# Phase ends without a wait for the last store, absent units passed by, and fewer clock-keeping products

### Which function is being tuned?

```python
# layer 0, for x and encoder states ctx, both (16, 256, 512); 16 heads of 32
x = x + attention(split(ln(x) @ w_qkv + b_qkv), self_mask) @ w_ao + b_ao
x = x + attention(ln(x) @ w_q + b_q, ctx @ w_kv + b_kv, cross_mask) @ w_co + b_co
x = x + gelu(ln(x) @ w1 + b1) @ w2 + b2            # 512 -> 2048 -> 512
# layer 1, 32 heads of 16
xa = ln(x); sx = shift(xa, state1) - xa
t = tanh((xa + sx * maa_x) @ maa_w1)               # five groups of 32
xw, xk, xv, xr, xg = [xa + sx * (maa_j + t_j @ maa_w2_j) for j in "wkvrg"]
w = exp(-exp(time_decay + tanh(xw @ decay_w1) @ decay_w2))
r, k, v, g = xr @ Wr.T, xk @ Wk.T, xv @ Wv.T, silu(xg @ Wg.T)
for l in range(256):                               # per head, a 16 x 16 state s
    a = k_l[:, None] * v_l[None, :]
    y_l = r_l @ (faaaa * a + s); s = a + w_l[:, None] * s
x = x + (group_norm(y) * g) @ Wo.T
xc = ln(x); sxc = shift(xc, state0) - xc
x = x + sigmoid((xc + sxc * fmaa_r) @ fWr.T) * (relu((xc + sxc * fmaa_k) @ fWk.T) ** 2 @ fWv.T)
```

### What does the change do?

The waits for the last store at the end of phases a and b are taken out. These two stores count on semaphores of their own, which the next phase waits for before it overwrites the buffer (phase b, at piece 7 of its weights) or before it loads from the tensor (phase c, first body). The buffer that is stored from is now one tile, x_out, shared by all three phases. Phase b's staging buffers change places so that this one is used last. In phase c, body -2 passes by all units ahead of xaT0: each engine counts them once at the start. ScalarE's wait for the memsets moves to its first write of tT. Three constants lie in a slab of S. KEEP has 57 products in place of 106.

```diff
--- before.py
+++ after.py
@@ -158,7 +158,7 @@
             return ctx.enter_context(nc.semaphore(tag + name))
         x_in = w["x_in"]
-        xb = sb("xb", P, TC, C)
+        xb = w["x_out"]
         lnT = sb("lnT", P, KC, T)
         ln_parts = split("ln", P, KC, T)
         enc = sb("enc", P, TC, C)
@@ -368,7 +368,8 @@
                 def store(k, phase):
                     sp.wait_ge(out_ready, k + 1)
                     dst = x2_d[k] if phase == SELF else x3_d[k - B]
-                    sp.dma_start(dst, xb[:, :, :]).then_inc(out_stored, 16)
+                    done = dsem["x3_stored"] if isinstance(k, int) and k == 2 * B - 1 else out_stored
+                    sp.dma_start(dst, xb[:, :, :]).then_inc(done, 16)
                 def load_half(name, i):
@@ -430,7 +431,6 @@
                 store(2 * B - 2, CROSS)
                 load_xb(2 * B - 1, CROSS)
                 store(2 * B - 1, CROSS)
-                sp.wait_ge(out_stored, (2 * B + 1) * 16)
             @block.gpsimd
             def _(pool):
@@ -784,7 +784,7 @@
         x_in = w["x_in"]
         xb = sb("xb", P, TC, C)
-        x4 = sb("x4", P, TC, C)
+        x4 = w["x_out"]
         shared = sb("shared", P, 6, C * TC)
         lnT = shared[:, 0, :].rearrange("p (c n) -> p c n", c=KC)
@@ -827,7 +827,7 @@
             if i in W1:
                 return shared[:, 1 + i, :]
-            return [flat_parts(x4), flat_parts(xb), flat_parts(x_in), shared[:, 0, :]][i % 4]
+            return [flat_parts(xb), flat_parts(x_in), shared[:, 0, :], flat_parts(x4)][i % 4]
         def first(it):
             return isinstance(it, int) and it == 0
@@ -842,10 +842,12 @@
                 sp.sem_inc(x4_stored, 16)
                 sp.sem_inc(x_loaded, 16)
                 for i, (src, _) in enumerate(pieces):
+                    if i == KC + 1:
+                        sp.wait_ge(filled, units.filled(0, "lnT1"))
                     if i == KC + 2:
-                        sp.wait_ge(filled, units.filled(0, "lnT1"))
+                        sp.wait_ge(ln_split, 2)
                     if i == KC + 3:
-                        sp.wait_ge(ln_split, 2)
+                        sp.wait_ge(dsem["x3_stored"], 16)
                     if i >= KC + 4:
                         sp.wait_ge(weight_split, i - 3)
                     dst = stage(i)
@@ -864,8 +866,7 @@
                 sp.wait_ge(filled, units.filled(B - 1, "lnT1"))
                 sp.dma_start(x_in[:, :, :], x4_d[0]).then_inc(dsem["x_next"], 16)
                 sp.wait_ge(x4_ready, B)
-                sp.dma_start(x4_d[B - 1], x4[:, :, :]).then_inc(x4_stored, 16)
-                sp.wait_ge(x4_stored, (B + 1) * 16)
+                sp.dma_start(x4_d[B - 1], x4[:, :, :]).then_inc(dsem["x4_stored"], 16)
             @block.gpsimd
             def _(pool):
@@ -1111,7 +1112,7 @@
     LN1_AT = {"ln1_stats": 5, "ln1_root": 5, "ln1_norm": 6}
     RK_0 = 8
-    KEEP = {-2: {14: 4}, -1: {2: 14, 6: 6, 8: 5}, B: {1: 8, 4: 20, 5: 8, 8: 16, 11: 20}}
+    KEEP = {-2: {14: 3}, -1: {2: 3, 6: 3, 8: 2}, B: {1: 5, 4: 14, 5: 5, 8: 10, 11: 12}}
     ADD_XA_0 = (2, 2, 6, 7, 12)
     PART_OF.update({n + i: "back" for n in ("y", "zT", "o", "xcT", "kk", "rr", "kv") for i in "01"})
@@ -1167,7 +1168,7 @@
         S = sb("S", P, 4, KC, T)
         b0, b1, b2 = sb("b0", P, KC, T), sb("b1", P, KC, T), sb("b2", P, KC, T)
-        x5 = sb("x5", P, TC, C)
+        x5 = w["x_out"]
         state0 = sb("state0", P, KC)
         xcT = sb("xcT", P, KC, T + 1)
@@ -1188,9 +1189,9 @@
         spread = sb("spread", P, PLACES, P, dtype=F32R)
         gather = sb("gather", P, 56)
         same_u = sb("same_u", P, KC, P)
-        same_in = sb("same_in", P, P)
-        centre = sb("centre", P, P)
-        perm = sb("perm", P, 2, P)
+
+        same_in, centre = S[:, 3, 0, 0:P], S[:, 3, 0, P:2 * P]
+        perm = S[:, 3, 1, :].rearrange("p (a n) -> p a n", a=2)
         centred = sb("centred", P, 2, P)
         mix2 = sb("mix2", P, 3, C)
         w = {**w, **{n: sb(n, P, *shape) for n, shape in WEIGHTS_C.items() if n != "decay_w2"}}
@@ -1260,6 +1261,12 @@
         def before(k, start):
             return isinstance(k, int) and k < start
+
+        PASSED_BY = [n for n, _, _ in units.uses[:units.at["xaT0"]]]
+
+        def passed_by(k, name):
+            return isinstance(k, int) and k == -2 and name in PASSED_BY
+
         def last(k):
             return isinstance(k, int) and k == B
@@ -1331,6 +1338,8 @@
                                  vlow[0:64, :, :].rearrange("p c n -> p (c n)")).then_inc(v_stacked, 16)
                 def body(k, parts, par):
+                    if first(k):
+                        sp.wait_ge(dsem["x4_stored"], 16)
                     if "back" in parts:
                         sp.wait_ge(out_stored, 16 * k)
                         sp.dma_start(x5[:, :, :], x_d[k - 1]).then_inc(x5_loaded, 16)
@@ -1454,8 +1463,7 @@
             @block.scalar
             def _(act):
-                act.wait_ge(zeros_ready, 1)
-                act.sem_inc(emptied["act"], units.per["act"])
+                act.sem_inc(emptied["act"], units.per["act"] + len([n for n in PASSED_BY if reader_of(n) == "act"]))
                 def constants():
@@ -1530,6 +1538,8 @@
                             nc.scalar.copy(xaT[:, :, 0], state1[:, :])
                         affine(k, name, xaT, 1, "rln1_w", "rln1_b").then_inc(done, 1)
                     elif what == "t":
+                        if before(k, -1):
+                            act.wait_ge(zeros_ready, 1)
                         for j, n in enumerate("wkvrg"):
                             row, place = MIX_AT[n]
                             op = nc.scalar.activation(tT[row:row + DM, place, :], channels(k, name)[DM * j % P:DM * j % P + DM, DM * j // P, :],
@@ -1592,6 +1602,8 @@
                 def take(k, names, parts, par):
                     for name in names:
+                        if passed_by(k, name):
+                            continue
                         if part_of(name) in parts:
                             move(k, name, par)
                         elif reader_of(name) == "act":
@@ -1635,7 +1647,7 @@
             @block.vector
             def _(dve):
-                dve.sem_inc(emptied["dve"], units.per["dve"])
+                dve.sem_inc(emptied["dve"], units.per["dve"] + len([n for n in PASSED_BY if reader_of(n) == "dve"]))
                 def bias_rows(names, count):
                     dve.wait_ge(bias_filled, count)
@@ -1717,7 +1729,7 @@
                 def take(k, names, parts, par):
                     for name in names:
-                        if reader_of(name) == "dve":
+                        if reader_of(name) == "dve" and not passed_by(k, name):
                             if part_of(name) in parts:
                                 read(k, name, par)
                             else:
@@ -1826,6 +1838,8 @@
             @block.tensor
             def _(pe):
+                pe.sem_inc(filled, len(PASSED_BY))
+
                 def bias_rows(names):
                     for name in names:
@@ -2046,7 +2062,9 @@
         w = {"ident": sb("ident", P, P), "cols": sb("cols", P, NCOL), "neghalf": sb("neghalf", P, TC)}
         w["x_in"] = sb("x_in", P, TC, C)
-        dsem = {n: ctx.enter_context(nc.semaphore("loaded_" + n)) for n in ("ident", "cols", "x_next")}
+
+        w["x_out"] = sb("x_out", P, TC, C)
+        dsem = {n: ctx.enter_context(nc.semaphore("loaded_" + n)) for n in ("ident", "cols", "x_next", "x3_stored", "x4_stored")}
         d["x2"] = nc.dram_tensor("x2", (B, T, C), F32, kind="Internal").ap()
         d["x3"] = nc.dram_tensor("x3", (B, T, C), F32, kind="Internal").ap()
         d["x4"] = nc.dram_tensor("x4", (B, T, C), F32, kind="Internal").ap()
```

### Where does the old version spend its time?

How to read it: one execution, slowest core, us unless ns; L and a number is a source line. 1 busy time by engine, 2 the same in 40 slices (tenths; PEclk the granted TensorE clock), 3 DMA queues, 4 the chain that set the end, 5 groups by cost and what they waited for, 6 DMA issues and landing times. The chain is left out here.

```text
span 4055.9 us, 71591 instructions
## 1 busy us (share of the span) xinstructions
PE 3700.1 (91%) x21878; PEld 2832.9 (70%) x21878; DVE 2966.5 (73%) x6738; ACT 2033.8 (50%) x5166; POOL 1832.0 (45%) x1256
## 2 busy tenths in 40 slices
PE   7999999899999979999999879999999999999977
PEld 6777777777777768999999745656565656565545
DVE  6787778888888866566555467778777778777773
ACT  5777777777777766555545313323333333233321
POOL 5444444644444430000000056666666666666661
PEclk9999999999999989999999989999999999999989
DMA  5344434544444432100001200000000000000000
GB/s 150 94 111 107 108 93 111 155 118 118 109 121 127 122 98 87 47 31 31 31 31 47 108 23 14 25 25 24 25 24 25 24 20 24 22 24 24 19 19 16
DMA packets 143811, 256.61 MB, mean 63 GB/s; under 512 B 24384, under 2 KB 29248, under 8 KB 142624
## 3 DMA queue, kind: packets, MB, share of 16 engines
q1 hardware_dynamic: 143648, 254.48, 22.8%
HBM read 107.61 MB, written 33.55 MB: 35 GB/s over the span
## 5 line engine op out<-in xcount | busy, mean ns | idle before, releaser
L463 POOL TENSOR_TENSOR a_prob<-a_prob,a_rsums 128x512 f32<-128x512 f32 x512 | 542.4, 1061 | 778.6 <-DVE a_rsums L645 778.4
L1433 POOL TENSOR_TENSOR c_S<-c_S,c_rT 128x1024 f32<-128x1024 f32 x256 | 604.0, 2360 | 336.8 <-DVE c_S L1782 336.7
L535 ACT ACTIVATE a_prob<-a_t,a_tmin 128x256 f32<-128x256 f32 x1024 | 512.6, 501 | 362.4 <-DVE a_tmin L638 361.4
L1782 DVE TENSOR_TENSOR_SCAN c_S<-c_wT,c_vb 128x512 f32<-128x512 f32 x512 | 625.1, 1221 | 44.7 <-issue 2.3
L1777 DVE TENSOR_TENSOR c_vb<-c_kT,c_vb 128x510 f32<-128x510 f32 x512 | 351.3, 686 | 303.9 <-PE c_vb L1994 298.4
L634 DVE SCALAR_TENSOR_TENSOR a_ps_s<-a_ps_s,a_mask 128x512 f32<-128x512 f32 x512 | 357.2, 698 | 170.5 <-PE a_ps_s L741 100.2
L638 DVE CUSTOM_DVE_ANT_0 a_t<-a_ps_s,a_mneg 128x256 f32<-128x256 f32 x1024 | 394.1, 422 | 60.2 <-issue 0.7
L751 PE MATMUL a_ps_t<-w_ident,a_prob 128*128 128x128 f32 x2048 | 320.3, 279 | 34.3 <-ACT a_probT L545 22.7
L1994 PE MATMUL c_vb<-c_vhl,c_spread 128*128 128x512 f32 x512 | 295.9, 588 | 58.5 <-DVE c_S L1782 33.8
L741 PE MATMUL a_ps_s<-a_stack 96*128 96x256 f32 x1024 | 228.5, 305 | 82.3 <-DMA a_stack<-a_parts_qk 64.0
L545 ACT COPY a_probT<-a_ps_t 128x512 f32<-128x512 f32 x512 | 288.6, 564 | 1.6 <-PE a_ps_t L751 1.6
(11 more groups left out here) (257 smaller groups left out, 10095.7 us busy)
## 6 DMA issues: line engine op xcount, KB each, us to landing
a_stack<-a_parts_qk SPq DMA_DIRECT2D x768, 128.0 KB, 2.4
w_x_in<-x SPq DMA_DIRECT2D x48, 512.0 KB, 4.0
x<-a_xb SPq DMA_DIRECT2D x32, 512.0 KB, 2.8
w_x_in<-in_x SPq DMA_DIRECT2D x16, 512.0 KB, 3.6
a_xb<-in_x SPq DMA_DIRECT2D x16, 512.0 KB, 3.5
a_enc<-in_ctx SPq DMA_DIRECT2D x16, 512.0 KB, 4.5
a_xb<-x SPq DMA_DIRECT2D x16, 512.0 KB, 3.6
b_xb<-x SPq DMA_DIRECT2D x16, 512.0 KB, 4.2
```

The source lines that it names most:

```text
L463: nc.gpsimd.tensor_tensor(prob[:, h % 4, :, :], prob[:, h % 4, :, :], rsums[:, h, :].unsqueeze(2).to_broadcast([P, TC, T]), ALU.mult).then ...
L535: op = nc.scalar.activation(prob[:, n % 4, tc, :], t[:, n % 2, tc, :], ACT.Exp, bias=tmin[:, n, tc:tc + 1], scale=-1.0, accum_out=psums[:, ...
L1433: nc.gpsimd.tensor_tensor(S[:, n % 4, :, :], S[:, n % 4, :, :], rT[:, par, :, :], ALU.mult).then_inc(z_ready, 1)
L1782: nc.vector.tensor_tensor_scan(flat(pair(S[:, n % 4, :, :], i)), flat(pair(wT[:, par, :, :], i)), flat(x), 0.0, ALU.mult, ALU.add).then_in ...
```

### How fast was the old version?

| what | value |
|---|---|
| measured time, three runs | 4063.82, 4061.67, 4056.08 us |
| profiled execution: its own time, its span | 4057.72 us, 4055.9 us |
| PE, DVE, ACT, POOL busy share of the span | 91%, 73%, 50%, 45% |
| L1842 (unread products) in the trace | 202 records, 101 of them plain 128x128 products in two passes each |
| state columns (c_state), issue to landing, median | 3.5 us; the first is issued at 2269.28 us |
| x3 store, x4 store, issue to landing, median | 2.8 us, 3.3 us |
| L1682, the sum that makes the input of k0 and w (two instructions) | starts at 2289.26 us, 2.36 us for both |
| L1759, the gate in the last body | starts at 4000.24 us, 1.23 us |
| granted clock 2271 to 2280, 2280 to 2294, 2294 to 2316 us | 0.66, 0.76, 1.00 |
| granted clock 4003 to 4011, 4015 to 4030, 4030 to 4055 us | 0.92, 0.66, 1.00 |

### What did the forecast say?

TensorE is busy 91% of the span, but the borders and phase c's first two and last bodies are one serial chain. Gains 4.8 + 1.6 + 4.2 = 10.6 us take 4061.7 to 4051 us, 8 in 10 between 4044 and 4057.

### Did it help?

The edit hardly moved the run time (-0.49%).

The changed kernel takes 4042.78 us (median of five runs, 4038.02 to 4043.50) against 4061.67 us before. The ratio is 0.9951 with a 95% interval of 0.9936 to 0.9965: faster by 0.35% to 0.64%, or 14 to 26 us. The forecast was 4051 us with a range from 4044 to 4057 us, so the direction was right and the gain was nearly twice what was forecast. The profiled execution took 4043.0 us (span 4041.2 us); the one of before took 4057.72 us (span 4055.9 us) and was one of the quicker ones of its kernel, so the two traces show 14.7 us of the difference.

A forecast was written before the change was run, and what follows sets the result against it.

The forecast's parts named there:

- The steady loops stay as they are: Steady loops of all three phases: unchanged, no gain; the change acts only at borders and phase c's first two and last bodies.
- The borders: From a to b and b to c: of 3.4 and 3.2 us about 0.8 stays, each gives 2.4, together 4.8 us.
- Counting the absent units of the first body at once, instead of waiting for each: Phase c, body -2: transposes come sooner, ScalarE then waits for state columns until 2272.8 instead of 2274.4, gaining 1.6 us.
- Fewer unread products: Phase c's first two bodies and last body: fewer products ahead of waiting work, together 4.2 us.
- The reason given for the first: Ahead of k0: starts 3.7 us earlier, but the lower clock until 2294 to 2295 takes back 2.2 us, leaving 1.4 us.
- The second: Last body: 8 products become 5 and 20 become 12, giving 0.6 and 1.8 us; the summation at its start gains 0.4 us.
- The way to the slower side: k0, output projection and kk run at an unraised clock, three times 5 us lost, time 4066 us; chance of slower 0.03.

### Why the direction was right and the size wrong

The main cause of the outcome beyond the forecast is a side effect that the forecast excluded: instructions that were taken out ahead of the recurrence's loop moved the loop to another place in TensorE's instruction stream (from instruction 8377 to 8272), and TensorE now stands for less time each time the loop branches back to its start (a restart; there are five). In the two traces the loop gave 6.1 us; without them 4042.8 us would be, by estimate, about 4049 us, inside the forecast range. Putting 105 instructions that do nothing back ahead of the loop, and changing nothing else, brought TensorE's pause at a restart back from 0.99 to 2.47 us (2.49 us before the change), the five restart steps from 50.9 to 62.0 us in sum (59.1 before), and the time from 4042.8 to 4064.4 us, of which 12.7 us are these instructions' own time.

**"The steady loops stay as they are": this is the step that failed.** Their instructions did stay, their time did not. The prediction let the change act only at the borders, in the first two bodies and in the last, and put the loops at nothing. The loop of the recurrence went from 1337.4 to 1331.4 us in the two traces, with 8.2 us gained at five restarts and 2.1 us lost in other steps. That it is neither chance nor the new buffers and waits is shown from both sides: the changed kernel with the idle instructions has all of those and slow restarts; the kernel before with only the number of unread products cut from 106 to 57 has none of those, restarts at 9.2 us each on average in place of 11.8 us, and takes 4042.4 us, as fast as the whole change. Phases a and b begin their loops at the same places as before, and phase b took 746.5 us against 747.4.

**The borders, forecast at 2.4 us each: right.** They gave 2.1 and 2.4 us. With the two waits put back both borders took 3.3 and 3.2 us again; the time rose by 2.0 us by the medians, 4044.8 against 4042.8 us, inside the spread of the runs.

**Counting the absent units of the first body at once, instead of waiting for each, forecast at 1.6 us: wrong in this company.** The mechanism was right as far as it went: TensorE's transposes come at once, and ScalarE then waits for the state columns, 3.50 us after the phase's first load in place of 5.59. But TensorE pauses behind the early transposes, the granted clock of that stretch (2273 to 2280 us) is 0.64, and the next projection takes 5.39 us in place of 3.16. With the units taken one by one again and all else as changed, the kernel came 0.8 us sooner to the first step of the recurrence (70.7 us from the phase's first load against 71.5) and took 4037.8 us in place of 4042.8. That difference of medians is no larger than the spread of the runs; in the traces the loop gives 4.3 us of it (1327.1 against 1331.4 us). With all 106 products the way was 2.8 us shorter with the passing than before the change (73.7 against 76.4 us). These two kernels differ in the borders too, which can move the start by themselves: without the passing the transposes began 4.4 us after the first load with the old borders and 3.7 us with the new ones. The parts are not additive; why is not shown.

**Fewer unread products, forecast at 4.2 us: right in sum.** With them put back the trace lost 2.2 us ahead of the recurrence (forecast 1.4) and 2.0 us in the last body (forecast 2.8). The reason given for the first was off: the projection k0 was to run at the lower clock for a while, but ran 7.15 us at the full one (7.07 us before). The second is not sure: in six traces with 57 products the way from the last step of the recurrence to the end took 69.8 us four times and 72.6 us twice, and 71.9 us in both traces with 106. In both traces with 72.6 us the summation of the states and the centring products behind it, the first work of this body, ran at the lower clock (1.71 and 3.75 us with fewer products alone, against 1.06 and 2.02 us in the changed kernel).

**The way to the slower side, a clock that stays low ahead of three long projections: it did not come.** k0 and the last body's kk ran at the full clock (7.15 and 7.07 us for 32 records), the output projection lost 0.46 us (7.85 us against 7.39).

The sum: the parts that the change was made for gave 11.4 us in the traces, forecast 10.6. The medians differ by 18.9 us and the traces by 14.7; the execution of before that was profiled took 4057.7 us, 4 us under its median, so the rest of the medians' difference is in no trace.

How a place becomes a pause can be followed in part. The branch back to the start of the loop has a record of its own on TensorE's sequencer. In the view by source line it stands as below (five restarts each; shortest, median and longest in ns), for the kernel before, the changed kernel, and the kernel before with fewer products alone:

```profile
L1273 PEldq COMPARE_BRANCH  x5: 3273/3322/3737, 2647.0 to 3475.9; - x5
...
L1280 PEldq COMPARE_BRANCH  x5: 4742/4811/5126, 2637.9 to 3464.9; - x5
...
L1273 PEldq COMPARE_BRANCH  x5: 3337/3516/4900, 2639.6 to 3459.6; - x5
```

The 40 restarts of all eight traces fall into three forms:

- Loop at instruction 8377 (the kernel before, and the changed one with 105 idle instructions; all ten restarts): the branch takes 3.3 to 3.9 us and the first instruction behind it starts, but the second starts only 2.9 to 3.5 us later. TensorE's products stand for 2.2 to 2.9 us.
- 15 restarts at the other places: the branch takes 3.3 to 3.9 us and the second instruction follows within 0.2 us. The products that are already issued last that long, and TensorE does not pause.
- The other 15: the branch takes 4.7 to 5.3 us, and TensorE pauses for 1.0 to 1.6 us.

So the shorter pause of the changed kernel comes with a longer branch; what it was spared is the second wait, behind the first instruction. The profile also shows that instructions come as transfers of their own. This is part 3 of the page of the changed kernel (packets, MB, share of 16 engines):

```profile
## 3 DMA queue, kind: packets, MB, share of 16 engines
q1 hardware_dynamic: 143648, 254.48, 23.1%
q8 instruction: 96, 1.57, 0.2%
q14 instruction: 72, 0.58, 0.0%
```

The 1.57 MB of q8 in 96 packets are 16.4 KB each. The Trainium skill, Runtime: NRT & Kernel Launch, section "Instruction fetch mechanics", says that instructions are refilled in 16 KiB blocks of 256, and that a taken branch to a place outside of what is held makes the engine wait for the fetch of the target's block. The size of q8's packets agrees with the page (those of q14 are 8 KB each), and so does a branch of 3.3 to 5.3 us that waits for no semaphore. In the trace's packet records one of q8 starts 0.7 to 1.6 us after the start of each of TensorE's 40 branches. With the loop at 8377 the next one starts only after the first instruction of the pass has started (at the second restart before the change: branch to 2858.07 us, packet from 2858.8 to 2860.0 us, second instruction at 2861.3 us). This reads as a block that ends right behind the loop's first instruction. In the 15 restarts with the long branch two packets start within 0.9 us of each other and are under way together.

What stays open is what decides between the second form and the third. TensorE's place alone does not: with the loop at 8344 (unread products put back) TensorE did not pause at any of five restarts. At 8305 it did not at eight of ten in two kernels, but did at all five of the changed kernel with 33 idle instructions. At 8272 (the changed kernel, and the same with the store waits put back) it paused at eight of ten. VectorE's loop has a place of its own: in the five kernels where it begins at instruction 1603 it pauses 0.7 to 1.8 us ahead of its scan at every restart, in the three where it begins at 1618 never. Where TensorE does not pause, this costs 0.4 to 0.6 us (steps of 9.3 to 9.6 us against 8.95). No run moved VectorE's loop by itself.

### What carries over to other kernels?

Before a gain or a loss of half a per cent is put down to the part that was changed, look at the steps in which a long loop starts again, on every engine: here the idle time that ended in "issue" at the first product of a pass was a cost of the stream and not of the work. Code ahead of a loop can change it, so compare a change of this size with a version that moves the loop by some instructions that do nothing, placed where the engine has time for them. Starting an engine's first work earlier is worth little if it then has a pause: look at the granted clock behind it as well.

### What did the runs show of the hardware?

- Moving a loop of about 2,000 TensorE instructions by 33 places, with VectorE's loop left at its place, changed its five restarts by 14.6 us in sum (62.0 us at 8377, 47.4 us at 8344), more than all that the change took out was forecast to give (10.6 us).
- TensorE's branch back to the start of this loop took 3.3 to 5.3 us; it was hidden as long as the products that had been issued ahead of it lasted. VectorE's own branch took under 0.1 us, and the instruction behind it started 2.7 to 3.1 us later.
- Increments of a semaphore in TensorE's stream, one after another, took about 0.15 us each: with 105 of them TensorE stood for 14.9 us between one product and the next (shown as "issue").
- Eight products of 128x128 at the start of the last body went ahead of groups at the full clock in both traces that had them (1.07 and 2.02 us); with five this was so in four traces of six.
